# Attention outputs divided with queries on partitions, through PE transposes, and all layer norms applied by ScalarE

### What does this kernel compute?

```python
x = LN(x + ssm_block(x))        # softplus, selective scan (16 states), a GELU MLP of width 1024
x = LN(x + causal_moe_block(x)) # causal attention, 16 heads of 16, then 2 of 8 experts per token
x = LN(x + lora_attention(x))   # full attention with LoRA-merged weights and biases
x = LN(x + sine_mlp(x))         # width 1024: relu(h + amp * sin(theta + 0.1 h))

# inside both attentions, and in every LN:
probs = softmax(q @ k.T / sqrt(16)); attn = (probs @ v) @ Wo.T
LN(x) = (x - mean(x)) * rsqrt(var(x) + 1e-5)
```

### What was edited?

- The DMAs that sort outputs and sums, and the reciprocals over 256 columns, are gone. TensorE transposes `pv` of a group (queries onto partitions), VectorE takes the reciprocals of 16 sums per partition and multiplies them into `o_tok`, TensorE transposes a half (eight heads) back, and ScalarE copies it to `attnT`. The columns of a V strip are now 16 values and then 16 ones.
- The new products take banks in the same rotation as scores and maxima; the last group and half of attention 1 are done in the next pass, among the query and key products.
- All seven layer norms of a pass are applied by ScalarE (scale and bias per partition) and no longer by VectorE; GpSimd makes the bias, -mean times the scale, in two more operations.
- The query and key products, their splitting into three bfloat16 parts and the B and C rows around them are cut finer and reordered. Scan step 14 is made in the expert stage in place of the stage after it.
- The causal mask of the scores is made with the same mask tile as that of the maxima, as the stationary operand.

The core of the diff:

```diff
+                if i % T == 1 and i // T:
+                    names.append((f"t{l}_{i // T - 1}", "dve"))
+                if i == 2 * T + 2:
+                    names.append((f"a{l}_0", "act"))
+            if l == 0:
+                names += [(f"t{l}_{NG - 1}", "dve"), (f"a{l}_1", "act")]
...
-            def move_pv(seq, l, gr):
-
-                g.wait_evac(sp, seq + 1, f"o{l}_{gr}")
-                half, r0 = gr // 2, gr % 2 * GH * HD
-                sp.dma_start(attnT[r0:r0 + GH * HD, half, :], pv[gr % 2][0:P:2, :]).then_inc(pv_moved[gr], 16)
-                sp.dma_start(sums[r0:r0 + GH * HD, half, :], pv[gr % 2][1:P:2, :]).then_inc(pv_moved[gr], 16)
...
+            def outputs_over(it, l, gr):
+
+                bank = g.wait_free(pe, it, f"t{l}_{gr}")
+                g.wait_evac(pe, it - 1 if l and gr == NG - 1 else it, f"o{l}_{gr}")
+                for t in range(T):
+                    mm = pe.transpose(bank[:, 0, t * P:(t + 1) * P], pv[gr % 2][:, t * P:(t + 1) * P], ident[:])
+                mm.then_inc(g.filled["main"], 1)
+
+            def outputs_back(it, l, half):
+
+                bank = g.wait_free(pe, it, f"a{l}_{half}")
+                g.wait_evac(pe, it, f"t{l}_{2 * half + 1}")
+                for t in range(T):
+                    mm = pe.transpose(bank[:, 0, t * P:(t + 1) * P], o_tok[:, t, :], ident[:])
+                mm.then_inc(g.filled["a"], 1)
 
...
-                            mm = pe.matmul(bank[:, j, 0:P], ident_bf[:], mask_kq[:], start=False, stop=True)
+                            mm = pe.matmul(bank[:, j, 0:P], mask_qk[:], ident_bf[:], start=False, stop=True)
...
+                in_product(seq, 0)
                 if prev is not None:
-                    out_product(prev, 1, w1, it)
-                token_out(it, "v0_", w0["v"], inT)
-                row(a[1], "c")()
-                row(a[2], "b")()
+                    outputs_over(it, 1, NG - 1)
+                g.wait_evac(pe, it, f"in0_{KD - 1}")
+                qk_product(seq, 0, w0, 0, 0)
+                qk_product(seq, 0, w0, 0, 1)
                 if prev is not None:
-                    sine_mlp(it, prev, nx, row(a[2], "c"))
+                    outputs_back(it, 1, 1)
+                b_row(a[0])
+                qk_product(seq, 0, w0, 1, 0)
+                c_row(a[0])
+                qk_product(seq, 0, w0, 1, 1)
+                b_row(a[1])
+                if prev is not None:
+                    bank = out_product(it, 1, w1, 0)
+                    out_product(it, 1, w1, 1, bank)
+                token_out(it, "v0_", w0["v"], inT, lambda: c_row(a[1]))
+                b_row(a[2])
+                if prev is not None:
+                    sine_mlp(it, prev, nx, lambda: c_row(a[2]))
...
                 attention(seq, 0, nx, SCAN_A0)
-                row(d[0], "b")()
-                out_product(seq, 0, w0, it)
-                row(d[0], "c")()
-                row(d[1], "b")()
+                b_row(d[0])
+                bank = out_product(it, 0, w0, 0)
+                outputs_over(it, 0, NG - 1)
+                c_row(d[0])
+                outputs_back(it, 0, 1)
+                out_product(it, 0, w0, 1, bank)
+                b_row(d[1])
...
+            def part_out(seq, l, half, j):
+
+                if j:
                     for n, name in enumerate("qk"):
                         act.wait_ge(rest_ready, seq * 8 + l * 4 + KD * half + n + 1)
                         act.activation(parts[name][half][:, 1, :], rest[n], ACT.Copy).then_inc(part1_ready, 1)
-                    if half == 0 and middle is not None:
-                        middle()
-
-            def attention(seq, l, ssm, steps):
+                    return
+                bank = g.wait_filled(act, seq + 1, f"qk{l}_{half}")
+                if half == 0:
+                    wait_past(act, qk_stored, (seq * 2 + l) * 4 * 16)
+                for n, name in enumerate("qk"):
+                    if l:
+                        ins = act.activation(parts[name][half][:, 0, :], bank[:, n, :], ACT.Identity,
+                                             bias=vec[:, V_BK if n else V_BQ, half:half + 1])
+                    else:
+                        ins = act.activation(parts[name][half][:, 0, :], bank[:, n, :], ACT.Copy)
+                    ins.then_inc(part0_ready, 1)
+
+            def normalised(seq, rstd, dst, src, scale, bias, done):
+
+                act.wait_ge(rstd, seq + 1)
+                for t in range(T):
+                    ins = act.activation(dst[:, t, :], src[:, t, :], ACT.Identity, scale=scale[:, t:t + 1], bias=bias[:, t:t + 1])
+                    if done is not y_done or t == T - 1:
+                        ins.then_inc(done, 1)
+                    else:
+                        ins.then_inc(last_done, 1)
+
+            def ln(seq, k, dst, src, done):
+                normalised(seq, rstd_ready[k], dst, src, rs[:, k, :], ve[:, k, :], done)
+
...
-                dve.wait_ge(ssm_rstd, seq + 1)
-                sstep.wait()
-                dve.wait_ge(ssm_var, seq + 1)
-                for t in range(T):
-                    dve.tensor_scalar(ssm_xn[:, t, :], x_tok[:, t, :], ssm_mv[:, t, 0:1], ssm_rs[:, t:t + 1],
-                                      ALU.subtract, ALU.mult).then_inc(ssm_xn_ready, 1)
...
+            def normalise_outputs(link, it, l, gr):
+
+                bank = g.wait_filled(dve, it, f"t{l}_{gr}")[:, 0, :].rearrange("p (t h c) -> p t h c", t=T, h=GH)
+                link(dve.reciprocal(recip[:], bank[:, :, :, HD]))
+                link.wait()
+                own = o_tok[:, :, gr % 2 * GH * HD:(gr % 2 + 1) * GH * HD].rearrange("p t (h d) -> p t h d", d=HD)
+                dve.tensor_tensor(own, bank[:, :, :, 0:HD], recip[:].unsqueeze(3).to_broadcast([P, T, GH, HD]),
+                                  ALU.mult).then_inc(g.evac["main", "dve"], 1)
...
-                def divide(half):
-
-                    for gr in (2 * half, 2 * half + 1):
-                        dve.wait_ge(pv_moved[gr], (seq * 2 + l + 1) * 2 * 16)
-                    for part in range(2):
-                        own = slice(part * L // 2, (part + 1) * L // 2)
-                        step(dve.reciprocal(sums[:, half, own], sums[:, half, own]))
-                        step.wait()
-                        dve.tensor_tensor(attnT[:, half, own], attnT[:, half, own], sums[:, half, own],
-                                          ALU.mult).then_inc(attn_ready, 1)
 
...
-                    if i == NSLOT - 3:
-                        divide(0)
-                divide(1)
+                    if i % T == 1 and i // T:
+                        normalise_outputs(step, it, l, i // T - 1)
...
-                split_qk(seq, 0, 0)
+                if prev is not None:
+                    mstep.start(prev)
+                    normalise_outputs(mstep, it, 1, NG - 1)
+                split_first(seq, 0, 0)
                 drive(a[0])
+                split_second(seq, 0, 0)
                 scan(a[0])
-                split_qk(seq, 0, 1)
+                split_first(seq, 0, 1)
+                drive(a[1])
+                split_second(seq, 0, 1)
+                scan(a[1])
                 if prev is not None:
-                    up_norm(prev, it, lambda: drive(a[1]))
-                else:
...
+            def rstd(bias, rs_ap, mean_var, link):
+
+                link(pool.tensor_scalar(bias, mean_var[:, :, 1], EPS, None, ALU.add))
                 link.wait()
-                return pool.tensor_tensor(rs_ap, ve_ap, neghalf[:], ALU.pow)
+                link(pool.tensor_tensor(rs_ap, bias, neghalf[:], ALU.pow))
+                link.wait()
+                link(pool.tensor_tensor(bias, mean_var[:, :, 0], rs_ap, ALU.mult))
+                link.wait()
+                return pool.tensor_tensor(bias, bias, minus1[:], ALU.mult)
```

More of the change, by code:

```diff
@@ L214, in build @@
         attnT = fT
-        sums = zt
+        o_tok = zt[:, 0, :].rearrange("p (t c) -> p t c", c=P)
         wide = sb("wide", [P, KF, L])
@@ L292, in build @@
         m_moved = [sem(f"m_moved{k}") for k in range(2)]
-        pv_moved = [sem(f"pv_moved{k}") for k in range(NG)]
+        head_step, head_ready = sem("head_step"), sem("head_ready")
         pv_done, attn_ready = sem("pv_done"), sem("attn_ready")
@@ L326, in slot_uses, with in_uses, qk_use @@
                 else:
[L327 removed]
+                    out.append((name, engine, UNITS[(k + 1) % 3], "a" if name[0] == "a" else "main"))
                     k += 1
             return out
[L331 to L332 removed]
+        def in_uses(l):
+            return lin(f"in{l}_", KD, "act", [(4,), (5,)])
+        def qk_use(l, half):
+            return [(f"qk{l}_{half}", "dve", UNITS[half], "qk")]
+        late_t = [(f"t1_{NG - 1}", "dve", UNITS[1], "main")]
+        late_a = [("a1_1", "act", UNITS[2], "a")]
         def v_uses(l):
```

(135 more changed lines are left out.)

202 lines of the change are left out of this document (75 added, 127 removed).

### Where does the old version spend its time?

How to read it: one execution, slowest core, us unless ns; L and a number is a source line. 1 busy time by engine, 2 the same in 40 slices (tenths; PEclk the granted TensorE clock), 3 DMA queues, 4 the chain that set the end, 5 groups by cost and what they waited for, 6 DMA issues and landing times. The chain is left out here.

```text
span 5988.2 us, 64086 instructions
## 1 busy us (share of the span) xinstructions
PE 4364.2 (73%) x18192; PEld 2086.6 (35%) x18192; DVE 4105.5 (69%) x6504; ACT 2381.1 (40%) x3323; POOL 1629.0 (27%) x1291
## 2 busy tenths in 40 slices
PE   2477777687777777777777777877777777777777
PEld 0233333334333233333334333333332433333342
DVE  5576767767676776767767677676766767687555
ACT  2334434344343434425344243443435344253323
POOL 5441322313233231322313223132232313223000
PEclk9878888888888788888888787878888888887888
DMA  1101111110111101111011111101111011110201
GB/s 64 35 20 40 35 36 40 46 40 12 38 43 41 40 12 41 44 37 40 18 37 43 36 40 44 36 18 38 42 43 40 12 39 44 39 39 17 59 19 43
DMA packets 117046, 216.57 MB, mean 36 GB/s; under 512 B 15600, under 2 KB 87216, under 8 KB 104128
## 3 DMA queue, kind: packets, MB, share of 16 engines
q1 hardware_dynamic: 116672, 212.02, 12.7%
HBM read 118.11 MB, written 58.72 MB: 30 GB/s over the span
## 5 line engine op out<-in xcount | busy, mean ns | idle before, releaser
L1532 POOL TENSOR_TENSOR cs<-state,c_row 128x512 f32<-128x512 f32 x480 | 719.9, 1500 | 2194.3 <-ACT c_row L815 1759.8
L1190 DVE TENSOR_REDUCE mx<-ps_u 128x2 f32<-128x1024 f32 (+3 forms) x1024 | 1005.5, 1018 | 213.4 <-PE ps_u L609 101.4
L873 ACT ACTIVATE wide<-ps_u 128x1024 f32<-128x1024 f32 (+3 forms) x1024 | 849.1, 865 | 616.1 <-PE ps_u L634 307.6
L609 PE MATMUL ps_u<-qkT 96*128 96x512 bf16 (+3 forms) x2048 | 704.2, 421 | 155.6 <-DVE mx L1190 48.8
L631 PE MATMUL ps_u<-qkT 99*128 99x512 bf16 (+3 forms) x2048 | 648.3, 399 | 213.7 <-DMA qkT<-m_rows 149.5
L1090 DVE TENSOR_TENSOR_SCAN state<-decay,drive 128x512 f32<-128x512 f32 x512 | 643.2, 1293 | 79.1 <-POOL cs L1532 53.6
L1536 POOL TENSOR_TENSOR acc<-acc,cs 128x512 f32<-128x512 f32 x480 | 654.1, 1363 | 69.1 <-POOL cs L1532 61.0
L651 PE MATMUL ps_o<-wide,v_strip 128*32 128x512 f32 (+3 forms) x4096 | 517.1, 580 | 14.4 <-ACT wide L873 10.6
L564 PE MATMUL ps_b<-bc_parts,pick 96*128 96x512 bf16 x512 | 224.9, 439 | 367.4 <-DVE drive L1078 258.5
L1212 DVE RECIPROCAL zt<-zt 128x256 f32<-128x256 f32 x128 | 223.0, 1742 | 333.1 <-DMA zt<-pv 333.1
L631 PEld LDWEIGHTS ps_u<-qkT 99*128 99x128 bf16 x2048 | 197.2, 106 | 665.6 <-issue 259.5
(11 more groups left out here) (209 smaller groups left out, 7015.4 us busy)
## 6 DMA issues: line engine op xcount, KB each, us to landing
qkT<-scratch SPq DMA_DIRECT2D x384, 256.0 KB, 4.9
scratch<-wide SPq DMA_DIRECT2D x128, 384.0 KB, 4.3
fT<-pv SPq DMA_DIRECT2D x128, 128.0 KB, 2.7
zt<-pv SPq DMA_DIRECT2D x128, 128.0 KB, 2.8
x_tok<-in_x SPq DMA_DIRECT2D x16, 512.0 KB, 6.5
out<-base SPq DMA_DIRECT2D x16, 512.0 KB, 3.0
qkT<-m_rows SPq DMA_DIRECT2D x384, 4.0 KB
w_exp<-in_w_exp SPq DMA_DIRECT2D x1, 2048.0 KB
```

The costliest lines, as they stand in the source:

```text
L609: mm = pe.matmul(bank[:, j, 0:n], qT[0:KQK, h, qt * P:(qt + 1) * P], kT[0:KQK, h, 0:n], start=True, stop=bool(l))
L873: act.activation(prob[i % 2][:, u, :, 0:n], bank[:, :, 0:n], ACT.Exp, scale=QK_SCALE).then_inc(g.evac["main", "act"], 1)
L1190: dve.tensor_reduce(mx[:, qt, h:h + 2], bank[:, :, 0:n], AX.X, ALU.max).then_inc(g.evac["main", "dve"], 1)
L1532: pool.tensor_tensor(dst, state[half][:], c_row[n % 2][:], ALU.mult).then_inc(state_used, 1)
```

### How long did it take before?

| | |
|---|---|
| time, median of 3 runs | 5993.01 us (5988.37 to 5996.29) |
| profiled execution: time, span | 5989.95 us, 5988.2 us |
| mean granted TensorE clock | 0.824 |
| PE busy (matmul) | 4364.2 us, 73% |
| PE weight loads | 2086.6 us, 35% |
| DVE | 4105.5 us, 69% |
| ACT | 2381.1 us, 40% |
| POOL | 1629.0 us, 27% |
| mean of DMA traffic | 36 GB/s |

### Faster or slower?

Change in run time: +1.3%.

The changed kernel takes 6069.53 us (median of 4 runs, 6057.83 to 6082.67) against 5991.14 us of the kernel before: ratio 1.013, interval 1.0112 to 1.0147. It is slower, while it has less DMA traffic, less VectorE work and a higher clock.

What follows compares the result with a forecast made beforehand. The prediction took a loop of some 360 us per sequence with no engine full, bound by waits and turn-taking. Its terms, 4.5 + 2 + 5.5 − 5 − 2, were taken as 5 to 7 us, times 16 roughly 100: 5890 us, range 5770 to 6000.

Steps and rivals of the forecast that it cites:

- the norms' move off VectorE: All layer norms: VectorE loses reciprocals and seven norm applications, counted as 5.5 us gained per sequence.
- two more GpSimd operations per norm: Each norm's chain: about 0.6 us per operation, on the path of some norms, charged 2 us per sequence.
- The end of attention 0 without the DMA sort: End of attention 0: 10.5 us replaced by some 6 us, 4 to 5 us off the path per sequence.
- The stretch after attention 1: End of attention 1: finer order of query and key products may give 1 to 3 us.
- the new transposes: Twelve groups of four transposes per sequence, eight inside the attentions, adding 12 us of TensorE.
- The last norm off VectorE: Ahead of row maxima, where VectorE is busy 49.87 of 60 us: 2 to 3 us gained.
- Transposes and bank uses in the attentions: Eight of the twelve new transpose groups, in the attentions' PSUM bank rotation: 5 us charged per sequence.
- The strongest case against the forecast: Both attentions pay bank uses and transposes in full, each norm's chain adds 1.5 us: about 6060 us; slower given 0.16.

### Why was the prediction wrong?

The time was forecast to fall by about 100 us, to 5890, and rose by 78, to 6069.53.

**The main cause of the measured outcome.** ScalarE applies the norm of the next sequence's input ahead of the first GELU in its program, and that input arrives late, so all the GELUs and then TensorE wait. In the changed kernel ScalarE stands idle 14.73 us before that norm in a typical pass (212.8 us in the run) and TensorE 10.71 us for the first GELU (150.3 us in the run); the GELU MLP, from the first matmul with `w_fc` to the last with `w_proj`, takes 47.4 us per pass in place of 32.6. With that one application given back to VectorE the changed kernel took 5923.75 us, and with the input's load merely issued earlier 5909.53 us, both below the kernel before (5991). With both it took 5889.80. The kernel before with this one norm moved to ScalarE rose to 6044.77.

**The step that failed.** The sum gave the norms' move off VectorE 5.5 us of gain per pass and charged 2 us for two more GpSimd operations per norm, on the path of some; it put ScalarE's side at nothing, without a reason. Which engine's program a norm is put into, and what stands behind it there, was not asked. Behind the norm of the next sequence's input stand the GELUs of another sequence, which need nothing of it, and that place cost about 146 us of 6070. VectorE bears the same late input much better: with this norm given back to it, VectorE waited 216.1 us in the run for the input and TensorE for no GELU (0.0 us before the matmuls with `w_proj`, as in the kernel before). Loading the input earlier was worth 160 us with the norm on ScalarE (6069.53 to 5909.53) and 34 with it on VectorE (5923.75 to 5889.80). The Trainium skill, in PSUM — Partial Sum Buffer, section Engine vs sequencer instructions, says of ScalarE, VectorE and GpSimd that their queues are strict first in, first out; the trace agrees, with no GELU started in the 14.73 us although TensorE had begun to fill their banks.

**The same step was wrong for other norms as well.** The two more operations were priced at about 0.6 us each; together they took 0.56 us where GpSimd was undisturbed. But the whole way, from the end of a norm's statistics on VectorE to the transposes of TensorE that read the norm, grew by 2.7 us behind the experts (3.2 to 5.9), by 0.8 behind attention 0 and ahead of `w_fc`, and by 1.1 ahead of `w_up`: 5.5 us per pass at four places where TensorE waits. Behind the experts part of it is GpSimd itself, whose four operations take 3.3 us there and 1.7 elsewhere; why wasn't tested. All this is in the kernel of 5889.80 us too, so it isn't what separates the changed kernel from that one; what it costs in all wasn't measured alone.

**A second-order effect was missed too.** The next input lands in the tile `x_tok`, and its load stands on the DMA queue behind the exchange of queries and keys for attention 1. The rest of the change freed `x_tok` sooner but did not move the exchange forward as much: the stores of its second half were issued 10.7 us ahead of the release of `x_tok` in the kernel before (2631.01), and 1.0 us behind it in the changed one (2678.30). The kernel before issued the load 0.6 us after the release of `x_tok` (2641.68 to 2642.25, 0.1 to 1.7 us over the passes); the changed one 12.4 us after it (2677.29 to 2689.69). The stage got there earlier and its input did not. The Trainium skill, in DMA: Bandwidth & Descriptors, section Anatomy of one DMA — SWDGE (gpsimd) path, says that a semaphore wait of a DMA happens on the issuing sequencer before dispatch; the trace agrees, as the load stands behind the wait for the exchange's stores and the 3.74 us of its issues.

**Slower matmuls came on top of the wait.** Over 2647 to 2682 us of the kernel before, in the GELU MLP, the granted clock is 1.00 (2.4 GHz). In the changed kernel the same stage is granted a mixture of 2.4 and 1.2 GHz. Three windows of it (length; busy of PE, PEld, DVE, ACT, POOL; clock; share and GB/s of DMA):

```profile
2686.00:2693.00 7.00, 7.00 (x11) 3.12 (x12) 0.00 (x0) 0.00 (x0) 0.00 (x0) 0.66 0.89 214
2693.00:2704.00 11.00, 0.73 (x2) 0.00 (x0) 1.78 (x8) 3.57 (x6) 1.66 (x4) 0.71 0.23 54
2704.00:2731.00 27.00, 26.00 (x90) 17.26 (x90) 6.91 (x9) 11.48 (x14) 0.00 (x0) 0.93 0.00 1
```

Ahead of the stall, TensorE busy throughout, the mean is 0.66; in it, with TensorE busy 0.73 of 11 us, 0.71; behind it 0.93. The first of these is not the stall's doing, as the kernel with the norm on VectorE and the early load, which has no stall, shows it too:

```profile
2613.00:2619.00 6.00, 6.00 (x11) 2.67 (x12) 1.38 (x4) 1.96 (x3) 1.53 (x4) 0.77 0.87 198
2620.00:2646.00 26.00, 25.44 (x96) 16.84 (x95) 7.86 (x10) 10.48 (x12) 0.00 (x0) 1.00 0.03 6
```

So the 14.8 us fall into three parts. From the first matmul with `w_fc` to the first with `w_proj` it was 5.5 us in the kernel before, 7.3 with both edits and 18.0 in the changed kernel: 1.8 us of slower matmuls that stay with the change, and 10.7 of stall. From there to the last matmul with `w_proj` it was 27.0, 27.0 and 29.3: 2.3 us of slower matmuls behind the stall. The matmuls with `w_proj` took 269.4 us in the run against 243.1, 26 us more. In the 9 us ahead of the first window TensorE was busy 4.25 us at a clock of 0.88; why the clock falls there stays open.

**What held, and what was off in size.**
- The end of attention 0 without the DMA sort: 4 to 5 us forecast, 3.9 measured (10.5 to 6.6).
- The stretch after attention 1: 1 to 3 us forecast, 2.7 measured (32.4 to 29.7).
- A pass has eight norms and not seven, and the new transposes keep TensorE busy 8 us per pass (129.1 in the run) where 12 were forecast.
- The last norm off VectorE, ahead of the row maxima of attention 0: 2 to 3 us forecast; from the last sine product to the first scores it was 12.7 and is 13.2. That term is not there.
- Transposes and bank uses in the attentions: 5 us charged, 3.9 measured (0.8 and 3.1 longer). But little of it is TensorE's time: with every transpose made twice the time rose by 16 us in 5890, 1 us per pass. What makes attention 1 longer by 3 us stays open: the additional bank uses, or two norms on ScalarE within it. With the input's norm given back to VectorE it was 63.6 us long, with the early load as well 65.9, so part of it moves with the timing around it. This wasn't taken apart.
- Not in the sum at all: scan step 14 made in the expert stage. The stretch from the output product of attention 0 to the first query product of attention 1 grew by 6.5 us (55.6 to 62.1; 3.5 of it are two of the longer ways of the norms), and the next one, to the first matmul with `w_fc`, which holds the end of the scan, shrank by 11.2 (35.3 to 24.1). TensorE's wait for the scan's sum fell from 191.2 to 64.5 us in the run. That fits the moved step, but no run moved it alone.

**Two near hits that are luck.** With the norm given back and the load issued early the kernel took 5889.80 us, and 5890 was forecast. But that kernel has an edit that the change has not, a stretch that is 11.2 us shorter and was not in the sum, and 5.5 us of longer ways of the norms where a gain stood; with the norm given back alone it is 67 us below the kernel before and not 100. And the terms of the forecast add up to 5 us per pass, 80 us in 16 passes, the lower end of the "5 to 7" from which 100 was taken. The strongest case against the forecast, transposes and bank uses at their full time and 1.5 us more on each norm's chain, gave about 6060 us, close to the 6069.53 measured. Its norm chains were about right in size (0.8 to 2.7 us), its transposes were not, and the wait that decides the outcome is not in it: with all the transposes, all their bank uses and seven of the eight norms as in the change, the kernel ran in 5889.80 us.

### What carries over to other kernels?

When an operation moves to another engine, don't price its length alone: look up what that engine's program has behind it, and whether that needs it. A wait that costs little on one engine can hold up a whole stage on another; so place an operation that depends on a load behind the work that doesn't, or bring the load forward. And where a change makes one stream of a software pipeline faster, check the loads that were just in time: the queue that issues them keeps its own order.

### What did the runs show of the hardware?

- A reciprocal of 16 columns out of PSUM took 0.26 us on VectorE, one of 256 columns in SBUF 1.74 us. The layout with the sums in 16 columns made the eight of a pass fall from 13.9 to 2.1 us.
- Four applications of a norm over 128x256 took 2.07 us on ScalarE and 1.38 us on VectorE. Moving them is not a gain in length, only in who is busy.
- 768 more transposes of 128x128, with 87 us of TensorE's time, cost 16 us in the kernel with the norm on VectorE and the early load, where TensorE has idle time before groups that wait for other engines.
- A norm through VectorE, GpSimd and ScalarE, with its bias made by GpSimd, reached TensorE's transposes 4.3 us after its statistics (ahead of `w_up`); with VectorE applying it and no bias it was 3.1 us.
- A stall of TensorE was followed by slower matmuls: those with `w_proj` took 269.4 us in the changed kernel and 264.5 in the kernel before with that one norm moved, against 243.1 to 244.0 us in the kernels where TensorE hardly waits for the GELUs.
